# Rotary attention: maxima by half-height products of two heads, one pair on each side of the values, four score products in a row

### Which function is being tuned?

```python
H, Dh, Dr = 16, 8, 32
q = (x @ Wq + bq).reshape(B, S, H, Dh)
k = (x @ Wk + bk).reshape(B, S, H, Dh)
v = (x @ Wv + bv).reshape(B, S, H, Dh)
r = (x @ Wr + br).reshape(B, S, H, Dr)
q = jnp.concatenate([q, r], axis=-1)
k = jnp.concatenate([k, r], axis=-1)
scores = jnp.einsum('bhqd,bhkd->bhqk', q / math.sqrt(Dh + Dr), k)
attn = jax.nn.softmax(scores, axis=-1)
out = jnp.einsum('bhqk,bhkd->bhqd', attn, v).reshape(B, S, H * Dh)
return out @ Wo + bo
```

### What was edited?

The maxima no longer use the 120-row stack. Rows are laid out so that each half of the 128 rows holds the high parts and half of the low parts. For a head pair, a product of rows 0 to 63 for one head and one of rows 64 to 127 for the next go to two neighbouring banks, and one reduction takes both banks. There are two such pairs in each pass, one ahead of the four scores and one after them, ahead of the values. The exponential takes one head at a time, from three banks in turn (0 to 2); the values gather in bank 3; the pairs share banks 4 to 7 as two double banks. In the preparation, scaling moves to the bias step and the copies and subtractions are arranged for the new layout.

```diff
+HALF = P // 2
+R_HI, Q_HI, R_LO, Q_LO = 0, RD, RD + DH, RD + DH + RD // 2
...
-LEAD = 16
-RING = 3
-
-
-def chunks_at(i, kt):
-
-    first = MCH * (i + 1) + LEAD + 4 * kt
-    return [n if n < MCH * NB else None for n in range(first, first + 4)]
-
-
-def chunk_of(n):
-
-    b, r = divmod(n, MCH)
-    j, r = divmod(r, MCH // HG)
-    return b, j, r // NC, r % NC
+MPR = MCH // 2
+LEAD = MPR // 4
+
+
+def pairs_at(i, kt):
+
+    first = MPR * (i + 1) + LEAD + 2 * kt
+    return [n if n < MPR * NB else None for n in (first, first + 1)]
...
-            def ring_bank():
+            def ring_banks():
 
                 nonlocal turn
-                if turn >= RING:
-                    pe.wait_ge(ring_taken, turn - RING + 1)
+                if turn >= 2:
+                    pe.wait_ge(ring_taken, turn - 1)
                 turn += 1
-                return ps[5 + (turn - 1) % RING]
-
-            def max_scores(bank, head, tile, c):
-                return pe.matmul(bank, RQ[:, head, tile * P:(tile + 1) * P], RK[:, head, c * CT:(c + 1) * CT], start=True, stop=True)
+                return 4 + 2 * ((turn - 1) % 2)
...
+            def attend_scores(m):
+
+                if m >= HG * NT * NB:
+                    return
+                i, kt, j = m // (HG * NT), m // HG % NT, m % HG
+                if m % (HG * NT) == 0:
                     pe.wait_ge(mrow_ready, 16 * HG * (i + 1))
-                if i * 2 * NT + u >= 2:
-                    pe.wait_ge(rexp_done, i * 2 * NT + u - 1)
-                for j in range(2):
-                    head = i // NC * HG + 2 * (u % 2) + j
-                    mm = pe.matmul(ps[2 * (u % 2) + j], RK[:, head, u // 2 * P:(u // 2 + 1) * P],
-                                   RQ[:, head, i % NC * CT:(i % NC + 1) * CT], start=True, stop=True)
-                mm.then_inc(rscore_psum, 1)
-
-            def max_chunk(n):
+                if m >= 3:
+                    pe.wait_ge(rexp_done, m - 2)
+                head = i // NC * HG + j
+                pe.matmul(ps[m % 3], RK[:, head, kt * P:(kt + 1) * P], RQ[:, head, i % NC * CT:(i % NC + 1) * CT],
+                          start=True, stop=True).then_inc(rscore_psum, 1)
+
+            def max_pair(n):
 
                 if n is not None:
-                    b, j, t, c = chunk_of(n)
-                    bank = ring_bank()
-                    max_scores(bank, b // NC * HG + j, b % NC * TPC + t, c).then_inc(ring_psum, 1)
+                    b, hp, t, c = pair_of(n)
+                    bank, tile = ring_banks(), b % NC * TPC + t
+                    for k in range(2):
+                        rows, head = slice(HALF * k, HALF * k + HALF), b // NC * HG + 2 * hp + k
+                        mm = pe.matmul(ps[bank + k], RQ[rows, head, tile * P:(tile + 1) * P], RK[rows, head, c * CT:(c + 1) * CT],
+                                       start=True, stop=True)
+                    mm.then_inc(ring_psum, 1)
...
             def attend_values(i, kt):
 
-                pe.wait_ge(rexp_done, i * 2 * NT + 2 * kt + 2)
+                pe.wait_ge(rexp_done, HG * (i * NT + kt) + HG)
                 if kt == 0:
                     pe.wait_ge(vgrp_ready, i // NC + 1)
                     if i > 0:
                         pe.wait_ge(rosb_ready, i)
                 for j in range(HG):
-                    mm = pe.matmul(ps[4][32 * j:32 * j + 32, :], vgrp[:, kt, j, :], probs[:, kt % 2, j, :],
+                    mm = pe.matmul(ps[3][32 * j:32 * j + 32, :], vgrp[:, kt, j, :], probs[:, kt % 2, j, :],
                                    start=(kt == 0), stop=(kt == NT - 1))
                 mm.then_inc(rpv_psum, 1)
...
-            attend_scores(0, 0)
-            attend_scores(0, 1)
+            for m in range(3):
+                attend_scores(m)
             for i in range(NB):
                 for kt in range(NT):
-                    ahead = chunks_at(i, kt)
-                    last = kt == NT - 1
-                    if i < NB - 1 or not last:
-                        attend_scores(i + last, 0 if last else 2 * kt + 2)
-                    max_chunk(ahead[0])
-                    if i < NB - 1 or not last:
-                        attend_scores(i + last, 1 if last else 2 * kt + 3)
-                    max_chunk(ahead[1])
+                    ahead = pairs_at(i, kt)
+                    m = HG * (i * NT + kt) + 3
+                    max_pair(ahead[0])
+                    for k in range(HG):
+                        attend_scores(m + k)
+                    max_pair(ahead[1])
                     attend_values(i, kt)
-                    max_chunk(ahead[2])
-                    max_chunk(ahead[3])
                     if kt == 2 and i > 0:
                         block_out(i - 1)
...
-                    for half in range(2):
-                        act.wait_ge(rscore_psum, i * 2 * NT + 2 * kt + half + 1)
-                        act.activation(probs[:, kt % 2, 2 * half:2 * half + 2, :], banks[:, 2 * half:2 * half + 2, :], ACT.Exp,
+                    for j in range(HG):
+                        m = HG * (i * NT + kt) + j
+                        act.wait_ge(rscore_psum, m + 1)
+                        act.activation(probs[:, kt % 2, j, :], ps[m % 3], ACT.Exp,
                                        scale=1.0 / (S_ROT * S_ROT * (DH + RD) ** 0.5)).then_inc(rexp_done, 1)
...
+            def both_halves(stack, at, w):
+
+                return stack.rearrange("p h (a w) -> p h a w", a=2)[:, :, :, at:at + w]
+
+            def own_half(stack, at, w, other):
+
+                halves = stack.rearrange("p (g k) (a w) -> p g (k a) w", k=2, a=2)
+                return halves[:, :, 1:3, at:at + w] if other else halves[:, :, 0:4:3, at:at + w]
...
+            def take_scaled(c):
+
+                dve.wait_ge(qkv_psum, c + (NC * 3 + 1))
+                for j in range(2):
+                    steps.mark(dve.scalar_tensor_tensor(b4(qk[:, j, :]), b4(ps[2 + j]), S_ROT, rep(r_bqkv[:, j * D:(j + 1) * D], TPC),
+                                                        ALU.mult, ALU.add))
+                steps.mark(dve.tensor_tensor(vaug[:, bass.ds(c * TPC, TPC), :, 0:DH], ps[4].rearrange("p (t h d) -> p t h d", t=TPC, h=H),
+                                             rep(r_bqkv[:, 2 * D:3 * D], TPC).rearrange("p t (h d) -> p t h d", h=H), ALU.add))
+                steps.wait()
...
-                    dve.tensor_tensor(rr, ps[5 + t % 2], r_br, ALU.add).then_inc(r_taken, 1)
+                    dve.scalar_tensor_tensor(rr, ps[5 + t % 2], S_ROT, r_br, ALU.mult, ALU.add).then_inc(r_taken, 1)
                     dve.wait_ge(r_taken, c * TPC + (t + 1 + 2))
 
                     dve.wait_ge(rT_psum, c * (4 * TPC) + (4 * t + 4))
                     r3 = rr.rearrange("p (h w) -> p h w", w=RD)
-                    steps.mark(dve.tensor_scalar(rq[:, :, 0:2 * R].rearrange("p h (a w) -> p h a w", a=2),
-                                                 r3.unsqueeze(2).broadcast_to([P, H, 2, RD]), S_ROT, None, ALU.mult))
                     q3 = qk[:, 0, t * P:(t + 1) * P].rearrange("p (h d) -> p h d", d=DH)
                     k3 = qk[:, 1, t * P:(t + 1) * P].rearrange("p (h d) -> p h d", d=DH)
-                    steps.mark(dve.tensor_scalar(rq[:, :, Q0:Q0 + 2 * DH].rearrange("p h (a w) -> p h a w", a=2),
-                                                 q3.unsqueeze(2).broadcast_to([P, H, 2, DH]), S_ROT, None, ALU.mult))
-                    steps.done(dve.tensor_scalar(rk[:, :, Q0:Q0 + 3 * DH].rearrange("p h (a w) -> p h a w", a=3)[:, :, 0:3:2, :],
-                                                 k3.unsqueeze(2).broadcast_to([P, H, 2, DH]), S_ROT, None, ALU.mult))
-                    steps.mark(dve.scalar_tensor_tensor(rq[:, :, 2 * R:3 * R], r3, S_ROT, rq[:, :, 0:R], ALU.mult, ALU.subtract))
-                    steps.mark(dve.scalar_tensor_tensor(rq[:, :, Q0 + 2 * DH:Q0 + 3 * DH], q3, S_ROT, rq[:, :, Q0:Q0 + DH],
-                                                        ALU.mult, ALU.subtract))
-                    dve.tensor_copy(rk[:, :, 0:3 * R].rearrange("p h (a w) -> p h a w", a=3)[:, :, 0:3:2, :],
-                                    rq[:, :, 0:2 * R].rearrange("p h (a w) -> p h a w", a=2))
-                    steps.done(dve.scalar_tensor_tensor(rk[:, :, Q0 + DH:Q0 + 2 * DH], k3, S_ROT, rk[:, :, Q0:Q0 + DH],
-                                                        ALU.mult, ALU.subtract))
-                    dve.tensor_copy(rk[:, :, R:2 * R], rq[:, :, 2 * R:3 * R]).then_inc(rstack_ready, 1)
+                    kp = rk.rearrange("p (g k) w -> p g k w", k=2)
+                    steps.mark(dve.tensor_copy(both_halves(rq, R_HI, RD), r3.unsqueeze(2).broadcast_to([P, H, 2, RD])))
+                    steps.mark(dve.tensor_copy(both_halves(rq, Q_HI, DH), q3.unsqueeze(2).broadcast_to([P, H, 2, DH])))
+                    steps.mark(dve.tensor_copy(own_half(rk, Q_HI, DH, 0), k3.rearrange("p (g k) d -> p g k d", k=2)))
```

(119 more changed lines are left out.)

### Where does the old version spend its time?

How to read it: one execution, slowest core, us unless ns; L and a number is a source line. 1 busy time by engine, 2 the same in 40 slices (tenths; PEclk the granted TensorE clock), 3 DMA queues, 4 the chain that set the end, 5 groups by cost and what they waited for, 6 DMA issues and landing times.

```text
span 2193.8 us, 32911 instructions
## 1 busy us (share of the span) xinstructions
PE 1797.5 (82%) x12814; PEld 784.7 (36%) x12814; DVE 1336.4 (61%) x2794; ACT 1342.1 (61%) x1331; POOL 33.7 (2%) x82
## 2 busy tenths in 40 slices
PE   5867588888888775873976679999999999998388
PEld 4445311111111364552655423333333333332356
DVE  5685600000000464667877788888888888882687
ACT  1023599999999533221756536666666666667266
POOL 2000000000000000100000000000000000000000
PEclk9978799999999897885998989999999999999589
DMA  1000000000000000010000000000000000000100
GB/s 50 1 15 0 0 1 1 1 1 1 1 1 1 6 0 0 2 39 0 1 6 1 1 0 1 1 1 1 1 1 1 1 1 1 1 1 1 38 1 20
DMA packets 10520, 11.05 MB, mean 5 GB/s; under 512 B 1984, under 2 KB 8480, under 8 KB 10400
## 3 DMA queue, kind: packets, MB, share of 16 engines
q1 hardware_dynamic: 10400, 9.36, 1.5%
HBM read 8.25 MB, written 1.05 MB: 4 GB/s over the span
## 4 chain that ended last, share of the span: by engine, by line
PE 55%; ACT 18%; DVE 15%; issue 11%; DMA 0%; ACTq 0%; DVEq 0%; SPq 0%
ACT BIG L1223 13%; PE banks L1102 11%; PE banks L1056 11%; PE banks L1083 10%; PE banks L991 3%; PE banks L975 2%; PE banks L635 2%; DVE BIG L1802 2%; PE banks L825 2%; DVE W4K L1974 2%; PE banks L1029 1%; PE banks L586 1%; PE banks L910 1%; PE banks L914 1%; PE banks L800 1%
## 5 line engine op out<-in xcount | busy, mean ns | idle before, releaser
L1329 ACT ACTIVATE probs<-banks 128x1024 f32<-128x1024 f32 x512 | 496.3, 1021 | 265.1 <-PE banks L1083 264.6
L1958 DVE TENSOR_REDUCE W4K<-banks 128x1 f32<-128x512 f32 x944 | 590.2, 684 | 80.3 <-PE banks L1056 76.7
L1223 ACT ACTIVATE BIG<-banks 128x1536 f32<-128x1536 f32 x342 | 459.4, 1585 | 2.6 <-PE banks L663 2.5
L1056 PE MATMUL banks<-BIG 128*128 128x512 f16 x1024 | 350.1, 391 | 15.4 <-DVE W4K L1974 12.7
L1083 PE MATMUL banks<-BIG 128*128 128x512 f16 x1024 | 304.3, 380 | 4.0 <-DVE W4K L1983 2.5
L675 PE MATMUL banks<-BIG 128*32 128x512 f32 x2048 | 275.8, 611 | 6.0 <-DVE W4K L1643 5.6
L1102 PE MATMUL banks<-probs,W4K 128*32 128x512 f32 x2048 | 272.7, 605 | 0.4 <-ACT probs L1329 0.4
L1056 PEld LDWEIGHTS banks<-BIG 128*128 128x128 f16 x1024 | 80.7, 99 | 297.0 <-DVE W4K L1958 210.8
L663 PE MATMUL banks<-BIG 32*128 32x512 f16 x1024 | 134.4, 387 | 61.7 <-ACT BIG L1223 61.5
L1643 DVE COPY W4K<-banks 128x512 f32<-128x512 f32 x16 | 11.1, 691 | 268.0 <-PE banks L675 268.0
L1083 PEld LDWEIGHTS banks<-BIG 128*128 128x128 f16 x1024 | 97.4, 98 | 129.8 <-ACT probs L1329 22.2
(11 more groups left out here) (326 smaller groups left out, 1929.5 us busy)
## 6 DMA issues: line engine op xcount, KB each, us to landing
BIG<-in_m_w SPq DMA_DIRECT2D x2, 1024.0 KB, 5.6
BIG<-W4K SPq DMA_DIRECT2D x64, 1.0 KB
out<-X SPq DMA_DIRECT2D x1, 1024.0 KB, 5.1
a_proj<-in_a_proj SPq DMA_DIRECT2D x16, 1.0 KB
BIG<-in_f_B SPq DMA_DIRECT2D x1, 256.0 KB, 2.8
BIG<-in_f_A SPq DMA_DIRECT2D x1, 256.0 KB, 3.1
a_proj<-in_r_wr SPq DMA_DIRECT2D x1, 256.0 KB, 2.8
W4K<-in_r_br SPq DMA_DIRECT2D x1, 256.0 KB, 3.0
```

The source lines that it names most:

```text
L1056: return pe.matmul(bank, RQ[:, head, tile * P:(tile + 1) * P], RK[:, head, c * CT:(c + 1) * CT], start=True, stop=True)
L1223: act.activation(cprobs[:, m % CRING:m % CRING + w, :], banks[:, m % (2 * CW):m % (2 * CW) + w, :], ACT.Exp, scale=1.0 / (S_COS * S_COS * ...
L1329: act.activation(probs[:, kt % 2, 2 * half:2 * half + 2, :], banks[:, 2 * half:2 * half + 2, :], ACT.Exp, scale=1.0 / (S_ROT * S_ROT * (DH ...
L1958: dve.tensor_reduce(mxp[:, n // MCH % 2, n % MCH:n % MCH + 1], bank, AX, ALU.max).then_inc(ring_taken, 1)
```

### What were the times without the change?

| | |
|---|---|
| median of three executions | 2198.15 us (2197.19 to 2198.36) |
| profiled execution | 2195.9 us, span 2193.8 us |
| mean granted TensorE clock | 0.922 |
| PE, DVE, ACT busy over the span | 1797.5, 1336.4, 1342.1 us |
| 1500 to 1700 us: PE, DVE, ACT busy, granted clock | 199.88, 177.30, 136.96 us, 1.00 |
| maximum reduction, L1958, one 512-element bank | x944, mean 684 ns |
| exponential, L1329, two banks | x512, mean 1021 ns |

### Did it help?

Change in run time: +2.8%.

The changed kernel took 2259.02 us (median of four executions, 2255.03 to 2261.06) against 2197.67 us: ratio 1.0278, 95% interval 1.026 to 1.0296, so 61 us slower. The prediction was 2228 us with a range up to 2285 us; the direction was right, the loss twice as large as forecast.

The account below looks back on a forecast made before the run. The prediction took TensorE as the main loop's limit, with a new chain through ScalarE's exponential. Passes with maxima +12 us, last passes +9, block changes +4 and preparation +5 gave +30 us: 2228 us, range 2185 to 2285.

Parts of the forecast that it names:

- The wait: Main loop: the fourth score waits for the first one's exponential, so first to fourth score takes 1.14 us instead of 0.64.
- the slots around the wait: Main loop pass: 0.21 us for the fourth score, 2 x 0.21 for pairs, 0.1 extra; pass 2.88 us, +12 us over 236 passes.
- Half-height products do run side by side: Products for maxima: two half-height products likely overlap, so four slots become two, 0.43 us less a pass.
- The passes without maxima: Last 20 or so passes of the main loop: from 2.0 us to 2.45 us each, +9 us.
- The block changes: Where blocks change: the copy of the values, hidden before, falls behind the last exponential, +4 us.
- The preparation: Before the main loop: one more 512-element operation of 0.69 us in each of 16 tiles, about half exposed, +5 us.
- The sum: Whole kernel: all terms together, +30 us, giving 2228 us.
- The other side: Main loop: signals arrive sooner, first to fourth score 0.9 us, pass 2.65 us, time 2175 us; chance of faster 0.16.
- The feared lower clock: TensorE: idling in each pass could lower its granted clock and add time; no size given, range longer upward.

### Why was the prediction right in direction and wrong in size?

**The main cause.** The change cut the banks for scores from four, filled by two heads at a time, to three, filled one head at a time with four scores in a row. The fourth score then waits for the first one's exponential, and TensorE needs 1.08 us from the start of the first to the start of the fourth, where three slots without a wait would take 0.64 (a slot is the time from the start of one product to the next start). With this part alone put into the kernel before, a pass (one key tile) went from 2.83 to 3.26 us and the kernel from 2196.84 to 2301.80 us. The half-height pairs, which the change has in place of single products, won back only 0.22 us a pass: 3.04 us, 2259.02 us. That it is the wait and not the work was shown by one move in the changed kernel: with the second pair ahead of the fourth score instead of behind it the same instructions took 2184.37 us, though that order has one change of shape more. With the three banks kept, the order alone thus decided between 61 us more and 12 us less than before. No run had four banks for single heads.

**The wait, forecast at 1.14 us from first to fourth score, measured at 1.08.** The mechanism was right and the size 0.06 us too long. The trace after has 0.43 us from the score to ScalarE (forecast 0.47), 0.60 us for the exponential (0.60) and 0.05 us back to TensorE (0.07). The 0.47 us was read from before, where ScalarE waited for the second of two scores and took both banks at once; why it followed later there isn't shown.

**The step that failed: the slots around the wait.** The prediction gave the fourth score and both pairs 0.21 us each, and 0.1 us once for the step to the values, so a pass of 2.88 us (its terms add up to 2.87) and a loss of 12 us over 236 passes. Measured were 0.32 us for the fourth score, 0.32 for the pair ahead of the scores, and 0.32 for the pair ahead of the values; only the last was in the sum. The 0.21 us had been read from products that stand ahead of one of their own shape. Where the shape changes (128 rows to twice 64, or 128 columns to 32) the slot is 0.32 us. That makes 0.22 us more, less the 0.06 us of the wait: 3.04 us, and 0.21 x 236 = 50 us lost. The evidence is in the runs: with the score part alone the fourth score took 0.22 us to a product of its own shape, and in the changed kernel 0.32 us to another. With both pairs ahead of the scores the first took 0.22 and the second 0.32 us, the ordinary pass fell to 2.94 us, and the kernel took 2247.08 us. The Trainium skill, page "TensorEngine Tiling (Array Packing)", section "Tiling Modes", Key Properties, says that a change of the tiling mode, not of the tile alone, drains TensorE. The trace agrees in this: each change of shape lengthened a slot by about 0.1 us at the full granted clock, and there are four a pass now where there were two, while the two halves of a pair, which differ in the tile alone, started together. Whether the 0.1 us is the drain and nothing else, no run separates.

**Half-height products do run side by side.** The prediction took this from 32-row products that each needed 0.13 us. Right: the two halves of a pair start together, and of two pairs behind each other the first takes 0.22 us, what one full product takes. A pair standing alone still gains little, 0.32 us where two full products take 0.43, for the change of shape takes half of the gain.

**The passes without maxima, forecast at +9 us, came to +6 us.** The prediction took 2.0 us for such a pass before, from twenty ScalarE instructions in 20 us at two a pass. One of the twenty is the copy of a block's sums, and the ordinary passes there took 1.97 and 2.26 us in turn; each takes 2.40 now. The 20 passes went from 42.5 to 48.5 us.

**The block changes, forecast at +4 us for a copy that would no longer be hidden.** The size fits, the reason doesn't. The first pass of a block took 3.04 us, as the others: the pair between the fourth score and the values covers the copy. What grew are two other passes: with the block's transposes, from 3.27 to 3.63 us, and with the transpose of the maxima, from 3.14 to 3.44 us. Beyond the longer ordinary pass that is 0.15 and 0.09 us, 3.6 us in 15 blocks.

**The preparation, forecast at +5 us, came to about +2 us.** VectorE's instructions in it take 0.70 us more in each tile, as forecast, but most of that is hidden. From the bias step that opens the stage to the first exponential it is 145.7 us in the kernel before and 145.5 with the score part alone, and 147.7, 147.2 and 147.2 us in the changed kernel and its two other orders. What hides the rest isn't shown.

**The sum.** 50 us for the passes with maxima, 4 at the block changes and 6 in the last passes are 60 us, against 59.6 us between the last block copies. With 2 us of preparation they are 62, against 61 us between the medians. Against the forecast the slots added about 52 us, the shorter wait took back 14, and the last passes and the preparation 6 more: 32 us, of the 31 missing.

**The other side.** The way named to a faster kernel was only 0.9 us from first to fourth score. It was 1.08 us. A shorter wait wasn't needed to come out ahead: with the second pair inside it the kernel took 2184.37 us, 0.6% less than before. The feared lower clock didn't come; from 1500 to 1700 us the granted clock stayed 1.00, its full level, with TensorE busy for 182.97 of 200 us.

### What carries over to other kernels?

Count banks against products issued in a row. Here four scores ran on three banks, and the last one carried a full round through the engine that empties the first, 1.08 us; other counts were not run. If the banks can't be had, put independent products inside the round instead of beside it; here that one move was worth 75 us. And price a product by the one that follows: each change of shape took about 0.1 us, half of what packing two products gained. Putting the two pairs side by side saved one change and 0.1 us in each ordinary pass, but only 12 us in all, since in two passes of each block TensorE then stood waiting.

### What did the runs show of the hardware?

A slot of TensorE depends on what stands next to it: at the full granted clock a 512-column float16 product took 0.21 to 0.22 us ahead of one of its own shape and 0.31 to 0.32 us ahead of another, be it 128x128 to 64x128, back, 64x128 to 128x32, or 128x128 to 128x32. From the start of a score to the next product that needs its bank it took 1.08 us: 0.43 us to ScalarE's start, 0.60 us for the exponential of 512 elements and 0.05 us back. VectorE's reduction of two banks took 1.23 us against twice 0.68 us for one each; in bursts the gain was smaller, 2.36 us for four banks in two instructions against 2.48 in four.
